# Perceiver head: finer transfers in another order, key products by halves of 256 tokens

**Profiler page.** The page is one execution under the profiler, slowest core; times in us unless marked ns, Lnnn a source line. Parts: engine busy times, 40 slices in busy tenths (PEclk is TensorE's granted clock), DMA queues, the critical chain, the costliest instruction groups (busy, mean ns, idle before and its releaser), DMA issues.

```text
span 896.2 us, 14101 instructions
## 1 busy us (share of the span) xinstructions
PE 881.7 (98%) x4486; PEld 708.6 (79%) x4486; DVE 617.6 (69%) x992; ACT 509.3 (57%) x916; POOL 369.0 (41%) x212
## 2 busy tenths in 40 slices
PE   8999999999999999999999999999999998999998
PEld 6888888888888888888888888888888887344443
DVE  5777777777777777777777777777777786522422
ACT  5566666666666666666666666666666663100000
POOL 4445555555554444444444444554555341000000
PEclk9999999999999999999999999999999999999999
DMA  6222121212010101010101010101010002936400
GB/s 237 89 77 76 67 81 60 86 55 90 27 47 23 47 23 47 23 47 23 47 23 47 23 47 23 47 23 47 23 48 24 1 28 118 443 146 278 188 1 12
DMA packets 12550, 64.12 MB, mean 72 GB/s; under 512 B 1904, under 2 KB 2672, under 8 KB 11376
## 3 DMA queue, kind: packets, MB, share of 16 engines
q1 hardware_dynamic: 11808, 63.58, 19.1%
q10 hardware_dynamic: 720, 0.25, 0.1%
HBM read 63.56 MB, written 0.26 MB: 71 GB/s over the span
## 4 chain that ended last, share of the span: by engine, by line
PE 89%; issue 6%; DVE 2%; DMA 2%; ACT 1%; SPq 0%; POOL 0%; POOLq 0%; DVEq 0%; ACTq 0%
PE kv_ps L634 10%; PE f_ps L624 10%; PE v_bank L547 10%; PE v_bank L548 10%; PE k_bank L547 10%; PE v_bank L549 10%; PE k_bank L548 10%; PE k_bank L549 9%; PE kv_ps L805 3%; PE v_bank L702 2%; PE k_bank L702 2%; DMA x_sb<-in_x 1%; PE k_bank L688 1%; DVE kf L912 0%; DVE keys L882 0%
## 5 line engine op out<-in xcount | busy, mean ns | idle before, releaser
L335 POOL TENSOR_TENSOR ksum_acc<-ksum_acc,kf 128x1024 f32<-128x1024 f32 x97 | 233.9, 2412 | 193.0 <-DVE kf L906 188.5
L430 ACT ACTIVATE fb<-f_ps 128x256 f32<-128x256 f32 x392 | 149.7, 382 | 177.3 <-PE f_ps L624 171.0
L899 DVE TENSOR_TENSOR kf<-f_ps,fb 128x256 f32<-128x256 f32 x392 | 165.3, 422 | 111.2 <-ACT fb L430 106.0
L328 POOL TENSOR_TENSOR ctx_lo<-ctx_raw,ctx_hi 128x512 fp32r<-128x512 f32 x94 | 123.1, 1310 | 177.7 <-ACT ctx_hi L405 177.7
L624 PEld LDWEIGHTS f_ps<-bd,keys 128*128 128x128 f32 x784 | 146.2, 188 | 35.1 <-DVE kf L899 2.4
L624 PE MATMUL f_ps<-bd,keys 128*128 128x256 f32 x784 | 156.0, 281 | 2.2 <-DVE kf L899 2.2
L547 PE MATMUL v_bank<-wv_hi,ctx_lo 128*128 128x512 f32 x388 | 153.2, 395 | 0.0
L547 PE MATMUL k_bank<-ctx_hi,wk_lo 128*128 128x512 f32 (+1 forms) x392 | 152.8, 390 | 0.0
L548 PE MATMUL v_bank<-wv_lo,ctx_hi 128*128 128x512 f32 x388 | 152.6, 393 | 0.0
L548 PE MATMUL k_bank<-ctx_lo,wk_hi 128*128 128x512 f32 (+1 forms) x392 | 152.2, 388 | 0.0
L549 PE MATMUL v_bank<-wv_hi,ctx_hi 128*128 128x512 f32 x388 | 150.9, 389 | 0.0
(11 more groups left out here) (185 smaller groups left out, 792.0 us busy)
## 6 DMA issues: line engine op xcount, KB each, us to landing
ctx_raw<-in_ctx SPq DMA_DIRECT2D x48, 512.0 KB, 3.3
early<-in_early SPq DMA_DIRECT2D x14, 512.0 KB, 4.3
swi_b<-in_swib SPq DMA_DIRECT2D x1, 4096.0 KB, 14.1
w_out<-in_wout SPq DMA_DIRECT2D x1, 4096.0 KB, 23.4
fc<-in_fc SPq DMA_DIRECT2D x1, 4096.0 KB, 34.1
early<-in_proj SPq DMA_DIRECT2D x1, 4096.0 KB, 12.3
swi_b<-in_fc SPq DMA_DIRECT2D x1, 4096.0 KB, 12.3
w_out<-in_proj SPq DMA_DIRECT2D x1, 4096.0 KB, 13.4
```

What stands on the lines that cost most here:

```text
L328: pool.tensor_tensor(ctx_lo[:, s, :, cols], ctx_raw[:, :, t % 2 * P:(t % 2 + 1) * P], ctx_hi[:, s, :, cols].bitcast(f32), ALU.subtract).th ...
L335: pool.tensor_tensor(ksum_acc[:, :].rearrange("p (j f) -> p j f", f=P), ksum_acc[:, :].rearrange("p (j f) -> p j f", f=P), kf[:, t % 2, :, ...
L430: act.activation(fb[:, i % 2, :, :], f_ps[i % 2][:, :].rearrange("p (j x f) -> p j x f", j=2, x=2) [:, :, 1, :], ACT.Copy).then_inc(fb_rea ...
L899: dve.tensor_tensor(kf[:, t % 2, 2 * i:2 * i + 2, :], f_ps[i % 2][:, :].rearrange("p (j x f) -> p j x f", j=2, x=2)[:, :, 0, :], fb[:, i % ...
```

**Starting point.**

| what | value |
|---|---|
| median of 3 runs (lowest to highest) | 897.54 us (897.27 to 897.81) |
| profiled execution, its span | 898.03 us, 896.2 us |
| TensorE matmul busy | 881.7 us (98%) |
| VectorE, ScalarE, GpSimd busy | 69%, 57%, 41% |
| key block, high part (L413), two instructions | 676 ns each |
| key block, low part (L882), two instructions | 738 ns each |

**Computes.**

```python
q = heads(_layernorm(x), Wq, bq)
k = heads(ctx, Wk, bk)
v = heads(ctx, Wv, bv)
q_prime = relu(einsum('bhnd,fd->bhnf', q, Wqf))
k_prime = relu(einsum('bhnd,fd->bhnf', k, Wkf)) * mask
kv = einsum('bhnf,bhne->bhfe', k_prime, v)
```

**Change tried.** The key weights are loaded and split by block (0, 1, then 2 and 3 together), and half 0 in two transfers of two 128-column groups of the model width each. Half 1 comes after the key weights and x. Its split is in two parts too, and VectorE alone makes the low parts of chunk 0. The key products of chunk 0 run over all four blocks for half 0, then the z0 transposes, then over all four blocks for half 1. ScalarE's split of the value weights moves behind the first key block, VectorE's share of it and the three other key blocks move ahead of the biased queries `q_T`.

```diff
...
 
         x_loaded = sem("x_loaded")
         ident_loaded = sem("ident_loaded")
-        wk_loaded = [sem("wk_loaded0"), sem("wk_loaded1")]
+        wk_loaded = [sem(f"wk_loaded{i}") for i in range(3)]
+        ctxa_loaded = [sem("ctxa_loaded0"), sem("ctxa_loaded1")]
         bdk_loaded = sem("bdk_loaded")
         bias_loaded = sem("bias_loaded")
         wq_loaded = sem("wq_loaded")
...
         qf_ready = sem("qf_ready")
         ctx_hi_ready = sem("ctx_hi_ready")
         ctx_lo_ready = sem("ctx_lo_ready")
+        ctx0_hi_ready = sem("ctx0_hi_ready")
         ctx0_lo_ready = sem("ctx0_lo_ready")
         k_done = sem("k_done")
         k_hi_ready = sem("k_hi_ready")
...
         fc_half_ready = sem("fc_half_ready")
         out_ready = sem("out_ready")
 
+        wk_parts = [slice(0, 1), slice(1, 2), slice(2, 4)]
+        ctx0_parts = [(ctx_raw, slice(0, 2), 0), (ctx_raw, slice(2, 4), 0), (ctx_raw_b, slice(0, 2), HALF),
+                      (ctx_raw_b, slice(2, 4), HALF)]
+
         block = ctx.enter_context(nc.Block())
 
 
...
 
         @block.sync
         def _(sp):
+            def load_wk(i):
+                sp.dma_start(wk_raw[:, wk_parts[i], :, :], wk_in[:, wk_parts[i], :, :]).then_inc(wk_loaded[i], 16)
+
+            load_wk(0)
             for b in range(2):
-                ms = slice(2 * b, 2 * b + 2)
-                sp.dma_start(wk_raw[:, ms, :, :], wk_in[:, ms, :, :]).then_inc(wk_loaded[b], 16)
-                if b == 0:
-                    sp.dma_start(ctx_raw[:, :, :], ctx_in[0, :, :, :]).then_inc(ctx_loaded, 16)
-                    sp.dma_start(ctx_raw_b, ctx_in[1, :, :, :]).then_inc(ctxb_loaded, 16)
+                ks = ctx0_parts[b][1]
+                sp.dma_start(ctx_raw[:, ks, :], ctx_in[0, :, ks, :]).then_inc(ctxa_loaded[b], 16)
+            load_wk(1)
+            load_wk(2)
+            sp.dma_start(x_sb[:, :], x_in).then_inc(x_loaded, 16)
+            sp.dma_start(ctx_raw_b, ctx_in[1, :, :, :]).then_inc(ctxb_loaded, 16)
+            sp.dma_start(ident[:, :], ident_in).then_inc(ident_loaded, 16)
             sp.dma_start(wv_raw, wv_in).then_inc(wv_loaded, 16)
-            sp.dma_start(x_sb[:, :], x_in).then_inc(x_loaded, 16)
-            sp.dma_start(ident[:, :], ident_in).then_inc(ident_loaded, 16)
             sp.dma_start(wq, wq_in).then_inc(wq_loaded, 16)
 
             def load_half(h):
 
-                sp.wait_ge(ctx_lo_ready, 2 * h - 2)
+                sp.wait_ge(ctx_lo_ready, 2 * h - 4)
                 sp.dma_start(ctx_raw[:, :, :], ctx_in[h, :, :, :]).then_inc(ctx_loaded, 16)
 
 
             sp.wait_ge(ctx0_lo_ready, 2)
-            load_half(2)
+            sp.dma_start(ctx_raw[:, :, :], ctx_in[2, :, :, :]).then_inc(ctx_loaded, 16)
             load_half(3)
 
             sp.wait_ge(wv_lo_ready, 2)
...
 
             def split_ctx_low(g, s, t):
 
-                pool.wait_ge(ctx_hi_ready, g - 1)
+                pool.wait_ge(ctx_hi_ready, g - TILES + 1)
                 cols = slice(t * P, (t + 1) * P)
                 pool.tensor_tensor(ctx_lo[:, s, :, cols], ctx_raw[:, :, t % 2 * P:(t % 2 + 1) * P],
                                    ctx_hi[:, s, :, cols].bitcast(f32), ALU.subtract).then_inc(ctx_lo_ready, 1)
...
                     if not (last and t == LAST_TILES - 1):
                         add_features(n + t, t)
 
-            for b in range(2):
-
-                pool.wait_ge(ctx_hi_ready, b + 1)
-                cols = slice(b * HALF, (b + 1) * HALF)
-                pool.tensor_tensor(ctx_lo[:, 0, KC - 1, cols], (ctx_raw, ctx_raw_b)[b][:, KC - 1, :],
-                                   ctx_hi[:, 0, KC - 1, cols].bitcast(f32), ALU.subtract).then_inc(ctx_lo_ready, 1)
             pool.wait_ge(consts_set, 3)
             rstd(1, 8, 1)
             pool.wait_ge(wv_hi_ready, 1)
...
             act.dma_start(mask[:, :], mask_in).then_inc(mask_loaded, 16)
 
             def split_ctx_high(h, s, t):
-                act.wait_ge(ctx_loaded, 16 * h)
+                act.wait_ge(ctx_loaded, 16 * (h - 1))
                 act.activation(ctx_hi[:, s, :, t * P:(t + 1) * P], ctx_raw[:, :, t % 2 * P:(t % 2 + 1) * P], ACT.Copy)\
                    .then_inc(ctx_hi_ready, 1)
 
...
                          keys=() if last else ((c + 1, 1 - s, t, k_bank, keys),),
                          splits=((2 * c + 4 + t // 2, s, t),) if t < splits else ())
 
-            def split_wk_high(b):
-                ms = slice(2 * b, 2 * b + 2)
-                act.wait_ge(wk_loaded[b], 16)
-                act.activation(wk_hi[:, ms, :, :], wk_raw[:, ms, :, :], ACT.Copy).then_inc(wk_hi_ready, 1)
+            def split_wk_high(i):
+                act.wait_ge(wk_loaded[i], 16)
+                act.activation(wk_hi[:, wk_parts[i], :, :], wk_raw[:, wk_parts[i], :, :], ACT.Copy).then_inc(wk_hi_ready, 1)
+
+            def split_ctx0_high(i):
+                raw, ks, at = ctx0_parts[i]
+                act.activation(ctx_hi[:, 0, ks, at:at + HALF], raw[:, ks, :], ACT.Copy).then_inc(ctx0_hi_ready, 1)
 
             split_wk_high(0)
-            act.wait_ge(ctx_loaded, 16)
-            act.activation(ctx_hi[:, 0, :, 0:HALF], ctx_raw[:, :, :], ACT.Copy).then_inc(ctx_hi_ready, 1)
+            for i in range(2):
+                act.wait_ge(ctxa_loaded[i], 16)
+                split_ctx0_high(i)
+            split_wk_high(1)
+            split_wk_high(2)
             act.wait_ge(ctxb_loaded, 16)
-            act.activation(ctx_hi[:, 0, :, HALF:CHUNK], ctx_raw_b, ACT.Copy).then_inc(ctx_hi_ready, 1)
-            split_wk_high(1)
+            split_ctx0_high(2)
+            split_ctx0_high(3)
             act.wait_ge(bdk_loaded, 16)
             act.activation(bd[:, 0, :], bdk, ACT.Copy).then_inc(bd_hi_ready, 1)
-            act.wait_ge(wv_loaded, 16)
-            act.activation(wv_hi[:, :, :], wv_raw, ACT.Copy).then_inc(wv_hi_ready, 1)
             act.wait_ge(bias_loaded, 32)
             for m in range(KC):
                 keys_high(0, 0, m, k_first[m], CHUNK)
+                if m == 0:
+                    act.wait_ge(wv_loaded, 16)
+                    act.activation(wv_hi[:, :, :], wv_raw, ACT.Copy).then_inc(wv_hi_ready, 1)
                 split_ctx_high(2 + m // 2, 1, m)
             for t in range(TILES):
                 tile(t, t, first=t < 2, keys=((1, 1, t, k_bank, CHUNK),), splits=((4 + t // 2, 0, t),))
...
                 pe.matmul(out_ps, st_hi, mv_lo, start=False, stop=False, **kw)
                 return pe.matmul(out_ps, st_hi, mv_hi, start=False, stop=stop, **kw)
 
-            def keys_0(m, b):
+            def keys_0(m, b, first=False):
 
                 cols = slice(b * HALF, (b + 1) * HALF)
                 for k in range(KC):
+                    if first and k % 2 == 0:
+                        pe.wait_ge(ctx0_lo_ready, 2 * b + k // 2 + 1)
                     last = three(k_first[m][:, cols], wk_hi[:, m, k, :], wk_lo[:, m, k, :], ctx_hi[:, 0, k, cols],
                                  ctx_lo[:, 0, k, cols], k == 0, k == KC - 1)
                 if b == 1:
...
 
             def keys(c, s, m, jobs, n=CHUNK):
 
-                pe.wait_ge(ctx_lo_ready, TILES * c + n // P - 2)
+                pe.wait_ge(ctx_lo_ready, TILES * (c - 1) + n // P)
 
                 pe.wait_ge(k_lo_ready, 2 * (KC * c + m))
                 for k in range(KC):
...
 
             pe.wait_ge(consts_set, 3)
             keep_warm(6, ksum_acc[:, 0:P], ksum_acc[:, 0:D])
-            pe.wait_ge(wk_lo_ready, 1)
-            for b in range(2):
-                pe.wait_ge(ctx0_lo_ready, b + 1)
-                pe.wait_ge(ctx_lo_ready, b + 1)
-                keys_0(0, b)
-                keys_0(1, b)
-            pe.wait_ge(wk_lo_ready, 2)
-            for m in (2, 3):
-                for b in range(2):
-                    keys_0(m, b)
-                if m == 2:
-                    pe.wait_ge(ident_loaded, 16)
-                    pe.wait_ge(z0_ready, 2)
-                    transposes(f_ps[0], z0).then_inc(z0T_done, 1)
+            for m in range(KC):
+                if m < 3:
+                    pe.wait_ge(wk_lo_ready, m + 1)
+                keys_0(m, 0, m == 0)
+            pe.wait_ge(ident_loaded, 16)
+            pe.wait_ge(z0_ready, 2)
+            transposes(f_ps[0], z0).then_inc(z0T_done, 1)
+            for m in range(KC):
+                keys_0(m, 1, m == 0)
             pe.wait_ge(z0T_ready, 1)
             pe.wait_ge(wq_loaded, 32)
             for m in range(KC):
...
                     dve.tensor_scalar(qf_T[:, 4 * b:4 * b + 4, :], kv_bank[b].rearrange("p (k t) -> p k t", k=4),
                                       0.0, None, ALU.max).then_inc(qf_ready, 1)
 
-            def wk_low(b):
-                ms = slice(2 * b, 2 * b + 2)
-                dve.wait_ge(wk_hi_ready, b + 1)
-                dve.tensor_tensor(wk_lo[:, ms, :, :], wk_raw[:, ms, :, :], wk_hi[:, ms, :, :].bitcast(f32),
-                                  ALU.subtract).then_inc(wk_lo_ready, 1)
-
```

(35 more changed lines are left out.)

**Effect.** The kernel now needs 0.78% more time.

The changed kernel took 904.85 us (904.16 to 906.23, six runs) where the kernel before took 897.79 us (897.27 to 899.45, six runs) beside it: ratio 1.0078, interval 1.0065 to 1.0091, or 7.1 us slower. The profiled execution took 904.16 us with a span of 902.4 us, the shortest of its six.

The account below looks back on a forecast made before the run. The steady part was taken as bound by TensorE, so the end of its head counts. Query features 3.6 us late, with no slack to recover, plus 0.6 us at half speed gave 901.7 us, range 899.6 to 903.6.

Parts of the forecast that it names:

- The start of the key products: TensorE's head: earlier first tokens buy nothing, as six dummy products hold TensorE until about 9 us and key products follow directly.
- The saving ahead of the query projection: TensorE's head: the 1.39 us wait for z0 goes, with some 0.6 us beside it; projection begins near 21.3 us.
- The chain to the late queries: Late value-weight split delays half 3, last key block and biased queries; query features begin near 32.9 us, 3.6 us lost.
- GpSimd's share of the value weights: GpSimd's low part of the value weights: 2.41 us, beginning at 20.4 us instead of 15.39.
- The clock: TensorE after its long idle wait may run its first products at half speed: 0.6 us counted, up to 2 us possible.
- The sum: Whole kernel: 3.6 us lost at the query features plus 0.6 us for half speed, giving 901.7 us.
- The other side: Half 3 buffered before ScalarE reaches its split: 2 us saving stays, about 895.8 us; chance of over 0.2% faster 0.09.

**Why the prediction had the mechanism right and the size too small.**

**Main cause.** The change made the kernel 7.1 us slower (904.85 us against 897.79 us) because it moved two pieces of work in the queues of ScalarE and VectorE; its transfers and its product order cost nothing of themselves. ScalarE splits the value weights only after the first key block; that makes GpSimd's low parts late, they free the one context buffer late, and context half 3 arrives late. VectorE makes the biased queries only after the last key block, and that block stands behind half 3 in ScalarE's queue. TensorE waits 6.6 us for the biased queries, and its clock falls to half while it waits. With both pieces put back and all else of the change kept, the kernel took 896.86 us, 0.9 us faster than before. With only the biased queries put back it took 901.58 us, with only the value weights' split put back 901.17 us. The two together gave back 8.0 us, one alone 3.3 or 3.7 us, since each alone still leaves TensorE an idle stretch (4.0 and 3.0 us) with the lower clock behind it. The new product order has a part in the price of the two places: it ends the first key block's products near 17.1 us, where the old one ended them near 13.7, and the value weights' split now stands behind that block. The two moves under the old product order were not run.

**The start of the key products: right.** The forecast was that the earlier first tokens buy nothing, since dummy products hold TensorE until about 9 us. The key products began at 8.91 us after the change and at 8.81 before.

**The saving ahead of the query projection: right.** A start near 21.3 us was forecast, 21.25 was measured, against 23.31 before.

**The chain to the late queries: the right links in the right order, but one was sized 1 us too short.** The forecast had the value weights' split begin at 18.4 us (18.61 measured), GpSimd's share at 20.4 (20.61), the two low context parts end at 25.4 to 26.4 (26.50), half 3's high part come near 28.9 (29.76), the biased queries end near 32.9 (33.83), and TensorE wait over 5 us (6.59). The mis-sized term is GpSimd's share of the value weights. It was taken at 2.41 us, as before the change, and the later links were then worked out from near the lower end of the range for the low parts. That the upper end, 26.4, lies near the measured 26.50 is luck: it comes out with 3.59 us for the two context parts, as before, and they took 2.52. After the change both shares are released by the same event: VectorE's ran from 20.57 to 21.79, and GpSimd's, begun at 20.61, took 3.40 us. That 1.0 us went through every later link: the query features began 4.6 us late, not 3.6.

**The clock: named, and sized too small.** 0.6 us was counted for it, for the first products behind the wait, with up to 2 us possible. All of the query features ran at the lower level, not only the first, and took 1.5 us longer (3.28 us to the next product, against 1.81 us with the wait filled by dummy products). In the trace the granted clock stands at 0.50 (1.2 GHz) from about 31 us until 37 us, after an idle stretch that began at 27.3. By the Trainium skill, "TensorE: Matmul & The Clock Gate", section "Part 1: The HAM clock gate", the throttled level is the default and activity releases it; the trace agrees, with full clock before the idle stretch, half clock at its end, and full clock again behind the first products from 37 us on.

**The sum.** 3.6 and 0.6 us were forecast, 4.2 us in all. In the profiled execution it was 4.6 and 1.5 us, 6.1 of the span's 6.2 us. So two terms were too small, GpSimd's share by 1.0 us and the clock by 0.9 us. The medians lie 7.1 us apart, 0.9 us more than the profiled executions: that of the changed kernel was 0.7 us under its median, that of the kernel before (898.03 us) 0.2 us above its own. What makes the median execution of the changed kernel longer than the profiled one stays open. The longest of the six had a mean granted clock of 0.992, but the other four had 0.996, as the profiled one had. The head itself differs between executions: in the profiled ones of the changed kernel and of its four edits the first key product began anywhere from 8.16 to 9.32 us, though nothing ahead of it differs in these kernels. So a difference of under about 1 us in start times between two single traces need not be the effect of an edit.

**The other side: not what happened.** The forecast's way to a faster kernel was that half 3 is in the buffer before ScalarE reaches its split. ScalarE waited 5.2 us for it, and it had waited 3.5 us before the change. Even with the value weights split early it waited 3.5 us, and that run came out at 901.17 us; the way to a faster kernel was to take the biased queries out from behind that wait as well.

**What to carry to other kernels.**

When the order of products changes, follow every queue that feeds them: an instruction that used to run early can land behind one that waits for a transfer, and then everything behind it in that queue inherits the wait. Put what TensorE needs soonest ahead of anything that can wait for a load, and price an idle stretch of TensorE at its length plus the work at half clock behind it, 1.5 us here. Where two engines' shares of one split get the same release, don't take both at the duration that they had one after the other.

**What the runs showed of the hardware.**

With the value weights' split put back alone, TensorE waited 3.0 us, and the clock fell just when the work had begun again: the query features took 3.68 us busy there (3.40 us to the next product), no less than the 3.52 us (3.28) after the wait of 6.6 us in the changed kernel. The shorter wait did not make the cost of the lower clock smaller.

GpSimd and VectorE held each other up when both subtracted from on-chip memory. GpSimd's share of the value weights took 3.40 us where VectorE's had begun 0.04 us before it, and 2.39 to 2.41 us where no subtraction of VectorE had begun before it. With the split put back early, GpSimd was at a context part (19.53 to 20.82) when VectorE's share began at 19.77, and that took 2.13 us in place of 1.22. In both, the one that began second lost about 1 us:

```profile
19.53 1.29 POOL L338 TENSOR_TENSOR ctx_lo<-ctx_raw,ctx_hi 128x512 fp32r<-128x512 f32 x1 [1.96 <-ACT ctx_hi L409]
```

```profile
19.77 2.13 DVE L983 TENSOR_TENSOR wv_lo<-early,wv_hi 128x1024 fp32r<-128x1024 f32 x1
```

By the Trainium skill, "GPSIMD Engine Reference", section "1. Specifications", GpSimd shares its interfaces to the on-chip memory with VectorE and contends with VectorE's instructions that have two inputs there. VectorE's subtractions here are such, and the trace agrees, with the 1 us as its number.

The 1 us is no fixed price. In the kernel before, VectorE began to scale z0, with one large input, 0.07 us behind GpSimd's share of the value weights (15.39 to 17.80):

```profile
15.46 2.81 DVE L874 TENSOR_SCALAR early<-x_sb,stat 128x256 f32<-128x256 f32 x2 [0.73 <-POOL stat L321]
```

The first of these two instructions took 2.49 us and the second 0.40; in the changed kernel, where GpSimd ran nothing beside them, both together took 0.73 us. In each of the three cases the one that began second lost most of what the first still had to run (1.0 of 1.2 us, 0.9 of 1.05, 2.1 of 2.3).
